# Decoder block on eight cores: the context's layer norm moved behind the self-attention's softmax and cut by batch, with folds and background jobs in other places

**Trace summary.** How to read it: one execution, slowest core, us unless ns; L and a number is a source line. 1 busy time by engine, 2 the same in 40 slices (tenths; PEclk the granted TensorE clock), 3 DMA queues, 4 the chain that set the end, 5 groups by cost and what they waited for, 6 DMA issues and landing times.

```text
span 210.7 us, 4444 instructions; the slowest of 8 cores (207.6 to 210.7 us)
## 1 busy us (share of the span) xinstructions
PE 198.2 (94%) x1795; PEld 155.2 (74%) x1795; DVE 111.0 (53%) x240; ACT 114.9 (55%) x281; POOL 54.3 (26%) x57
## 2 busy tenths in 40 slices
PE   8688799979999999999999999999999998999995
PEld 8673656958766564664569999899887886779995
DVE  4265842698847675641023253339797986013411
ACT  2136559615767655576352266631377787761762
POOL 5604584212029997000001130015000000102100
PEclk9999999999999999999999999999999999999999
DMA  6999353000000099993991000089500000000000
GB/s 145 217 286 327 131 206 71 2 0 5 0 0 3 0 219 191 228 201 88 345 336 71 5 0 0 3 303 283 215 0 3 0 3 2 3 3 0 3 0 11
DMA packets 3603, 20.60 MB, mean 98 GB/s; under 512 B 545, under 2 KB 1045, under 8 KB 2431
## 3 DMA queue, kind: packets, MB, share of 16 engines
q1 hardware_dynamic: 3583, 20.32, 34.8%
HBM read 15.65 MB, written 0.06 MB: 75 GB/s over the span
## 4 chain that ended last, share of the span: by engine, by line
PE 79%; DMA 7%; DVE 6%; ACT 2%; issue 2%; SPq 2%; POOL 0%; DVEq 0%
PE ps L1017 9%; PE ps L117 9%; DMA rows<-in_rows 7%; PE ps L669 7%; PE ps L1303 7%; PE ps L1294 7%; PE ps L1010 6%; PE ps L1011 5%; PE ps L1217 5%; PE ps L1203 4%; PE ps L526 3%; PE ps L241 3%; DVE xa_MP L810 2%; PE ps L519 2%; PE ps L650 2%
## 5 line engine op out<-in xcount | busy, mean ns | idle before, releaser
L777 ACT ACTIVATE arena<-ps 125x448 f32<-125x448 f32 x96 | 47.9, 544 | 21.2 <-PE ps L1011 13.1
L810 DVE TENSOR_REDUCE xa_MP<-ps 112x1 f32<-112x500 f32 x72 | 44.8, 674 | 13.9 <-PE ps L669 13.5
L117 PE MATMUL ps<-minus_half 128*128 128x128 f32 x230 | 32.5, 291 | 0.9 <-POOL euler L1559 0.9
L117 PEld LDWEIGHTS ps<-minus_half 128*128 128x128 f32 x230 | 30.4, 206 | 3.1 <-issue 2.0
L1330 ACT ACTIVATE arena<-ps,consts 128x112 f32<-128x112 f32 x64 | 17.2, 360 | 11.8 <-PE ps L1303 11.8
L185 POOL TENSOR_TENSOR ln_rstd<-ln_var,minus_half 112x1 f32<-112x1 f32 x9 | 5.0, 556 | 63.9 <-DVE ln_var L169 63.9
L1017 PE MATMUL ps<-arena,ytw 125*64 125x448 f32 x96 | 20.6, 551 | 0.0
L1203 PE MATMUL ps<-Q,KS 128*125 128x224 f32 x96 | 18.3, 285 | 1.2 <-ACT Q L762 0.8
L1203 PEld LDWEIGHTS ps<-Q,KS 128*125 128x125 f32 x96 | 15.6, 186 | 5.2 <-issue 1.8
L1010 PE MATMUL ps<-Q,YH 128*125 128x448 f32 x48 | 18.8, 391 | 0.0
L1011 PE MATMUL ps<-QM,YLM 128*125 128x448 f32 x48 | 17.5, 365 | 0.0
(11 more groups left out here) (175 smaller groups left out, 291.4 us busy)
## 6 DMA issues: line engine op xcount, KB each, us to landing
W<-in_w SPq DMA_DIRECT2D x4, 2048.0 KB
KS<-W SPq DMA_DIRECT2D x12, 375.0 KB, 6.8
V<-in_fold SPq DMA_DIRECT2D x1, 1280.0 KB, 17.2
arena<-in_a SPq DMA_DIRECT2D x2, 512.0 KB, 13.1
arena<-in_a SPq DMA_DIRECT2D x1, 1024.0 KB, 6.0
arena<-in_a SPq DMA_DIRECT2D x3, 256.0 KB, 10.6
arena<-in_ctxT SPq DMA_DIRECT2D x1, 750.0 KB, 14.0
arena<-in_ctx SPq DMA_DIRECT2D x1, 672.0 KB
```

Of the source, the lines that this page charges most:

```text
L117: self.nc.tensor.matmul(self.ps[:, bank, 0:128], some, some, start=True, stop=True, skip_group_check=True)
L777: nc.scalar.activation(K.PT[:, st % 2, i, :], K.ps[0:TT, self.SCORE_BANKS[n % len(self.SCORE_BANKS)], 0:UC], ACT.Exp, scale=self.scale).th ...
L810: nc.vector.tensor_reduce(K.xa_MP[0:BR, i:i + 1], K.ps[0:BR, self.MAX_BANKS[n % len(self.MAX_BANKS)], 0:KC], axis=AX.X, op=ALU.max).then_i ...
```

**Old kernel.**

| | before |
|---|---|
| median of 3 runs | 211.71 us (211.56 to 212.34) |
| profiled execution | 212.55 us, span of its slowest core 210.7 us |
| cores' spans | 207.6 to 210.7 us, granted clock 0.999 to 1.000 |
| busy, TensorE / VectorE / ScalarE / GpSimd | 94% / 53% / 55% / 26% |
| chain that ended last | TensorE 79%, DMA 7%, VectorE 6%, ScalarE 2% |

**Task.**

```python
x = x + L0_xattn(_layernorm(x), c)   # 16 heads of 32
x = x + L0_ffn(_layernorm(x))        # 8 experts, the two best of each row
x = x + L1_xattn(_layernorm(x), c)   # 16 heads of 8, keys and values are c @ Wk + bk, c @ Wv + bv
x = x + L1_ffn(_layernorm(x))        # 8 experts, the best one

# L0_xattn(xx, ee): _mha = attention, projection, residual, norm, gelu layer, projection, residual
x = _ln(xx, ln1_g, ln1_b)
x = x + _mha(x, x, *a1, causal=True)      # self-attention, 56 x 56 scores per head
x = _ln(x, ln2_g, ln2_b)
return x + _mha(x, ee, *a2, causal=False) # cross-attention, 56 x 1500; ee is normed over its 64 channels
```

**Change tried.** The context's rows are loaded after `rows` and no longer ahead of the value weights. Mean, centring, square and variance are done for each batch by itself, the mean after the softmax is normalised and the variance after `ln3a`. The first batch is scaled in three pieces on VectorE, two of them inside `ln2` and `ln_x2`; each y job waits for its own piece. The second batch is scaled between two halves of the query copies on GpSimd. Four key jobs instead of six stand before the first y job, and the other two stand where two value jobs stood; the value jobs move behind. The fourth fold stands behind `ln_x2`, and fillers are changed in four places.

```diff
@@ -464,15 +464,16 @@
 
 
 
-    BANKS = {"k": (1, 6, 0, 1, 6, 0), "y": (1, 0, 4, 2, 2, 2), "v": (0, 1, 3, 5, 7, 7)}
-    ORDER = "kkkkkkyyyvvyyyvvvv"
+    BANKS = {"k": (1, 6, 0, 1, 0, 1), "y": (1, 0, 4, 2, 2, 2), "v": (3, 5, 3, 7, 7, 7)}
+    ORDER = "kkkkyyykkyyyvvvvvv"
...
@@ -520,7 +521,7 @@
                                             self.ctxT[:, at + TT * j:at + TT * j + TT], self.wv1[u],
                                             start=True, stop=True, skip_group_check=True)
             else:
-                pe.wait_ge(self.y_scaled[i // NKC], 1)
+                pe.wait_ge(self.y_scaled[i // NKC], 1 if i // NKC else i + 1)
                 for j in range(4):
                     for r in (slice(0, 64), slice(64, 128)):
                         last = nc.tensor.matmul(ps[r, bank, TT * j:TT * j + TT], self.K.ytw[:, 4 * i + j, :],
...
         return t[:, NTT * u:NTT * u + NTT]
 
+    def row(self, i, u):
+        return self.batch(self.stat[0:TT, i, :], u)
+
+    def dve_mean(self, dve, o, u):
+        nc, mean = self.K.nc, self.row(0, u)
+        dve.wait_ge(*self.ctx_loaded)
+        o.then(nc.vector.tensor_reduce(mean, self.batch(self.y, u), axis=AX.X, op=ALU.add))
+        nc.vector.tensor_scalar(mean, mean, 1.0 / CTX_C, None, ALU.mult).then_inc(self.mean_ready, 1)
+
+    def pool_centre(self, pool, u):
+        pool.wait_ge(self.mean_ready, u + 1)
+        y = self.batch(self.y, u)
+        self.K.nc.gpsimd.tensor_tensor(y, y, along(self.row(0, u), CTX_C), ALU.subtract).then_inc(self.centred, 1)
+
+    def act_square(self, act, u):
+        act.wait_ge(self.centred, u + 1)
+        self.K.nc.scalar.activation(self.batch(self.K.ytw, u), self.batch(self.y, u), ACT.Square).then_inc(self.squared, 1)
+
+    def dve_variance(self, dve, o, u):
+        nc, var = self.K.nc, self.row(1, u)
+        dve.wait_ge(self.squared, u + 1)
...
-    def scale(self, eng, u):
-        rstd = self.batch(self.stat[0:TT, 2, :], u)
-        eng.tensor_tensor(self.batch(self.K.ytw, u), self.batch(self.y, u), along(rstd, CTX_C), ALU.mult).then_inc(self.y_scaled[u], 1)
-
-    def dve_scale(self, dve, u):
-        dve.wait_ge(self.rstd_ready, u + 1)
-        self.scale(self.K.nc.vector, u)
-
-    def pool_scale(self, pool, u):
-        pool.wait_ge(self.rstd_ready, u + 1)
-        self.scale(self.K.nc.gpsimd, u)
+
+
+    def dve_scale(self, dve, i):
+        dve.wait_ge(self.rstd_ready, 1)
+        t = slice(4 * i, 4 * i + 4)
+        self.K.nc.vector.tensor_tensor(self.K.ytw[:, t, :], self.y[:, t, :], along(self.stat[0:TT, 2, t], CTX_C),
+                                       ALU.mult).then_inc(self.y_scaled[0], 1)
+
+    def pool_scale(self, pool):
+        pool.wait_ge(self.rstd_ready, 2)
+        self.K.nc.gpsimd.tensor_tensor(self.batch(self.K.ytw, 1), self.batch(self.y, 1), along(self.row(2, 1), CTX_C),
+                                       ALU.mult).then_inc(self.y_scaled[1], 1)
 
 
 class CrossAttention:
...
@@ -940,7 +945,7 @@
         nc, K = self.K.nc, self.K
         if c == 0:
             pe.wait_ge(*self.x_ready)
-            pe.wait_ge(self.m_copied, 4)
+        pe.wait_ge(self.m_copied, c + 1)
         if c >= 2:
 
             pe.wait_ge(self.ql_done, NB * (c - 1))
@@ -970,15 +975,15 @@
             q = self.by_head(K.Q, low, c, u)
             nc.vector.tensor_tensor(q, self.q_psum(low, c, u), q.bitcast(F32), ALU.subtract).then_inc(self.ql_done, 1)
 
-    def pool_queries(self, pool):
+    def pool_queries(self, pool, chunks):
         nc, K, high = self.K.nc, self.K, slice(64, 128)
-        for c in range(4):
+        for c in chunks:
             for u in range(NB):
                 pool.wait_ge(self.qh_done, NB * c + u + 1)
                 nc.gpsimd.tensor_copy(self.by_head(K.QM, high, c, u),
                                       self.by_head(K.Q, high, c, u).bitcast(F32)).then_inc(self.qm_done, 1)
 
-        pool.wait_ge(self.qm_done, NB * HEADS // 4)
+        pool.wait_ge(self.qm_done, NB * chunks.stop)
 
     def dve_aside(self, dve):
         pass
...
@@ -1517,13 +1522,13 @@
             sp.dma_start(first_rows[:, :, :], d["x"]).then_inc(x_loaded, 16)
             sp.dma_start(consts[:, :], d["consts"]).then_inc(consts_loaded, 16)
             sp.dma_start(a1[:, 0:2 * 512], d["a1"][:, 0:2 * 512]).then_inc(a1_loaded, 16)
-            keys = d["ctx"].rearrange("b (r j) c -> r b j c", j=NTT)
-            for r in (slice(0, 112), slice(112, TT)):
-                sp.dma_start(ctx[r, :, :], keys[r]).then_inc(ctx_loaded, 16)
             sp.dma_start(a1[:, 2 * 512:3 * 512], d["a1"][:, 2 * 512:3 * 512]).then_inc(a1v_loaded, 16)
             sp.dma_start(wkv1, d["wkv1"]).then_inc(ctxT_loaded, 16)
             sp.dma_start(ctxT, d["ctxT"]).then_inc(ctxT_loaded, 16)
             sp.dma_start(rows[:, :, :], d["rows"]).then_inc(rows_loaded, 16)
+            keys = d["ctx"].rearrange("b (r j) c -> r b j c", j=NTT)
+            for r in (slice(0, 112), slice(112, TT)):
+                sp.dma_start(ctx[r, :, :], keys[r]).then_inc(ctx_loaded, 16)
             sp.dma_start(a1[:, 3 * 512:4 * 512], d["a1"][:, 3 * 512:4 * 512]).then_inc(a1o_loaded, 16)
             sp.dma_start(fold, d["fold"]).then_inc(fold_loaded, 16)
             sp.dma_start(a1[:, 4 * 512:], d["a1"][:, 4 * 512:]).then_inc(a1b_loaded, 16)
...
@@ -1565,16 +1570,20 @@
             pool.wait_ge(ln_xy.xa_ready, ln_xy.xa0 + 1)
             nc.gpsimd.memset(K.YLM[0:64, :].bitcast(F32), 1.0).then_inc(ylm_filled, 1)
             sa.pool(pool, sa_cleared)
-            bg.pool_centre(pool)
             sa.pool_mask(pool)
             nc.gpsimd.memset(K.QM[0:64, :].bitcast(F32), 0.0).then_inc(qm_cleared, 1)
+            bg.pool_centre(pool, 0)
+            bg.pool_centre(pool, 1)
+            ln3a.pool(pool)
             bg.pool_rstd(pool, 0)
-            ln3a.pool(pool)
-            bg.pool_rstd(pool, 1)
-            bg.pool_scale(pool, 1)
             ln2.pool(pool)
             ln_x2.pool(pool)
-            xl0.pool_queries(pool)
+            bg.pool_rstd(pool, 1)
+            pool.wait_ge(bg.rstd_ready, 2)
+            xl0.pool_queries(pool, range(2))
+            bg.pool_scale(pool)
+            pool.wait_ge(bg.y_scaled[1], 1)
+            xl0.pool_queries(pool, range(2, 4))
             xl0.pool_ones(pool, 0)
             xl0.pool_ones(pool, 1)
             xl0.pool_weights(pool)
...
@@ -1607,28 +1616,27 @@
             K.keep_clock(1, 4)
             sa.pe_scores(pe)
             bg.pe(pe, 3)
-            K.keep_clock(7, 6)
+            K.keep_clock(7, 4)
             sa.pe_values(pe)
             K.keep_clock(7, 2)
             sa_out.pe_base(pe)
             sa_out.pe(pe)
-            bg.pe(pe, 1)
             xl0.pe_fold(pe, range(2))
             ln3a.pe(pe)
             bg.pe(pe, 1)
             ff1.pe(pe)
-            bg.pe(pe, 1)
             ff1_out.pe_base(pe)
+            K.keep_clock(6, 2)
             ff1_out.pe(pe)
-            xl0.pe_fold(pe, range(2, 4))
+            xl0.pe_fold(pe, range(2, 3))
             bg.pe(pe, NKC)
             ln_x2.pe(pe)
-            K.keep_clock(6, 3)
+            xl0.pe_fold(pe, range(3, 4))
             xl0.pe_queries(pe, 0)
             xl0.pe_queries(pe, 1)
 
-            pe.wait_ge(bg.high_done, n_keys + NKC + 0)
-            pe.wait_ge(bg.low_done, bg.lows[n_keys + NKC])
+            pe.wait_ge(bg.high_done, n_first)
+            pe.wait_ge(bg.low_done, bg.lows[n_first])
             xa0.pe_first_max(pe, 0)
             xa0.pe_first_max(pe, 1)
 
...
@@ -1658,11 +1666,10 @@
             ff2_out.pe_base(pe)
             K.keep_clock(6, 4)
             ff2_out.pe(pe)
-            bg.pe(pe, 1)
-            K.keep_clock(2, 4)
+            bg.pe(pe, 2)
             ln_m0.pe(pe)
 
-            pe.wait_ge(bg.high_done, n_y + 2)
+            pe.wait_ge(bg.high_done, n_y + 3)
             K.keep_clock(2, 2)
             moe0.pe(pe)
             xl1.pe_bias(pe)
@@ -1672,7 +1679,6 @@
             xl1.pe_queries(pe)
             K.keep_clock(1, 10)
 
-            pe.wait_ge(bg.high_done, n_y + 2 + 0)
             xa1.pe_first_max(pe, 0)
             xa1.pe_first_max(pe, 1)
             bg.pe(pe, 1)
@@ -1680,7 +1686,7 @@
             pe.wait_ge(xl1.qs_done, NB)
             K.keep_clock(xl1.Q_BANK, 4)
             xa1.pe_first_max(pe, 2)
-            K.keep_clock(xl1.Q_BANK, 6)
+            bg.pe(pe, 1)
             xa1.pe_first_max(pe, 3)
             K.keep_clock(xl1.Q_BANK, 5)
 
...
@@ -1710,20 +1716,22 @@
             ln_xy.act(act)
             sa.act_projections(act, sa_cleared)
             sa.act_exp(act)
-            bg.act_square(act)
             bg.act(act, 3)
             sa.act_values(act)
+            bg.act_square(act, 0)
+            load_table(ACT.Gelu)
+            bg.act_square(act, 1)
+            xl0.act_fold(act, range(1))
+            ln3a.act(act)
+            xl0.act_fold(act, range(1, 2))
+            ff1.act(act)
             bg.act(act, 1)
-            load_table(ACT.Gelu)
```

(39 more changed lines are left out.)

**Estimate beforehand.** One serial chain through DMA, VectorE, TensorE and ScalarE was taken to bound the opening. 3.0 + 0.5 + 0.7 - 0.7 + 0.4 + about 0.3 made 4.2 us at the queries, net 3.9: 207.8 us, between 206.8 and 209.4.

**Effect.** The kernel now needs 2.4% less time.

The kernel took 206.57 us after the change (206.32 to 207.28, four runs) against 211.87 us before (211.56 to 212.34, four runs): a ratio of 0.9755, 95% interval 0.9722 to 0.9788, or 5.3 us. The cores' spans went from 207.6 to 210.7 us (median 208.4) to 203.7 to 205.5 us (median 204.5): the middle core gained 3.9 us, the slowest 5.2.

A forecast was written before the change was run, and what follows sets the result against it.

The forecast's parts named there:

- The softmax: Self-attention's opening: VectorE freed of context mean and bias-row wait, 3.4 us; TensorE allows 3.0 us, transposes near 20.5.
- The start of the scores: Opening, ahead of the softmax: first scores taken to arrive only at about 14.5 us, with no gain counted.
- Jobs, folds and scaling: Transposes to queries: key jobs 0.5 and 0.7, one fold 0.4, job 3 about 0.3, less 0.7 for GpSimd's power.
- The late stages: Cross-attention to experts' norm: two key jobs replace like-sized value jobs; one more value job's copy may cost 0.3 us.
- The way to slower: Before 40 us: fewer fillers and jobs drop the clock from 2.4 to 1.2 GHz, about 213 us; slower: 0.03.

**Why the prediction named the right mechanism and missed the size.**

**Main cause.** The largest part of the gain is that the self-attention's softmax no longer stands behind transfers and the context's mean; the smaller part is work taken off TensorE's path by moving jobs, folds and fillers. The loads, the norm's new places and the moved wait, without any of the moved jobs, took the kernel from 211.49 to 208.26 us (3.0 us by the ratio), and the moved jobs, folds and fillers alone took it to 209.62 us (1.9 us). The two ratios multiply to 0.9768, and the whole change measured 0.9755 (0.9722 to 0.9788). The load order carries 1.8 us of the first part (2.3 by the ratios): all of the change without it took 208.34 us against 206.57. In the two profiles, slowest core against slowest core, the gain splits like this:

| part | forecast, us | measured, us |
|---|---|---|
| start of the scores | 0 | 1.36 |
| scores to value transposes | 3.0 | 3.03 |
| value transposes to queries | 1.2 | 0.59 |
| queries to the end | -0.3 | 0.22 |
| sum | 3.9 | 5.2 |

**The softmax: right.** The forecast counted 3.0 us for VectorE no longer averaging the context ahead of the scores nor idling for the bias rows, with TensorE's key jobs and fillers as the new limit. From the first scores to the value transposes the slowest core took 9.91 us before and 6.88 after: 3.03 us. After the change all eight cores take 6.88 or 6.89 us, where they took 8.3 to 10.4, and the transposes wait for nobody. That TensorE is the limit shows with two fillers more (four matmuls of 0.11 us): all cores then took 7.33 or 7.34 us. That the size fits to 0.03 us is partly luck, since the same step gained 1.4 us on one core and 3.6 on another.

**The start of the scores: the step that failed.** The forecast started its sum at the scores, at the time they had on the slowest core before, and took the start of the stage as given. But they started at 13.62 us there, and at 12.26 us on the slowest core after. The 1.36 us that the sum lacked are slightly more than the 1.2 us between 207.8 and 206.57. The scores follow the first projection, which before had waited 1.89 us for its weights and started at 10.07 us; after the change it waits for no transfer on the slowest core and starts at 8.74 us. Before, the late weights did not set the time of the transposes, because the bias rows landed later still, and the chain that ended last ran through them:

```profile
5.05 15.12 DMA rows<-in_rows
```

With the wait for those rows gone, TensorE's own row of work sets the time of the transposes, and that row begins with the weights. That the weights come in time goes with the load order: with the context rows issued right behind those weights, the longest wait for them among eight cores was 0.81 to 2.49 us in six kernels, and the last core began at 8.96 to 10.41 us; with the rows issued later the wait was at most 0.50 us in four kernels, and the last core began at 8.46 to 8.81 us. How late they land differs from execution to execution, so how much of the 1.36 us is the load order and how much the chance of one profiled execution stays open: all of the change without the load order had its last start at 8.96 us. The Trainium skill, "DMA: Bandwidth & Descriptors", section "Why a DMA increments its semaphore by 16 and not by 1", says that a transfer runs on up to 16 engines that finish independently; no run here shows which part of the transfer was late.

**The slowest core is not one core.** The middle core gained 208.4 - 204.5 = 3.9 us; that the kernel's forecast says the same is chance, as it was worked out on the slowest core. Before, the wait for the bias rows was 2.22 us on the slowest core and 2.13 on the next, and 0.55 to 1.42 on the other six. VectorE's timeline on core 0 of the kernel before:

```profile
16.97 0.29 DVE L225 TENSOR_TENSOR base<-X,rows 112x128 f32<-112x128 f32 x1 [0.55 <-DMA rows<-in_rows]
```

A change that takes such waits away gains what the unluckiest core lost, here 5.2 us, since that core sets the time.

**Jobs, folds and scaling: size off both ways.** The forecast had 1.2 us from the transposes to the queries: 1.9 for two key jobs out of the chain, a fold behind the norm and part of a y job done beside it, less 0.7 for a scaling that waits for GpSimd's power. With jobs, folds and fillers alone this stretch took 14.8 us on seven cores against 16.46 before, 1.6 less; with the context's norm changed too it took 15.06 on six, so the norm's new places cost 0.2 and not 0.7. On the slowest core the first scaling did wait for the power (0.81 us), but was over at 29.85 us, before TensorE had the second norm's input ready, for which VectorE waited 0.28 us:

```profile
30.14 0.30 DVE L166 BATCH_NORM_STATS2 ln_stats<-ps 112x6 f32<-112x128 f32 x1 [0.28 <-PE ps L241]
```

So six cores gained 1.4 us, but the slowest gained 0.6: two waits that the forecast did not have appeared on it, as everything now comes earlier than the transfers behind it. Its fold waited 0.48 us for its weights (another core had this wait alone, 0.73 us, and took 15.50), and the context landed 1.19 us after VectorE was ready for it, so centring and squaring ran late and kept ScalarE from the norm's copy. The chain of waits after shows it:

```profile
5.62 15.00 DMA arena<-in_ctx
20.65 0.96 DVE bg_stat L576
...
21.89 1.48 POOL arena L582
...
23.39 0.84 ACT ytw L586
...
24.25 1.28 ACT L1713
...
25.75 0.73 ACT ytw L586
26.48 0.47 ACT W L921
26.96 0.36 ACT xnT L200
```

**The late stages: one term missing.** The forecast had a loss of 0.3 us for a value job more ahead of the experts' norm; the stretch from the cross-attention to the experts grew by 0.35. It put nothing, and gave no reason, for the second cross-attention, where a value job replaced a filler of six. Such a filler is twelve matmuls in the trace, 1.34 us on the chain, against 0.87 for the job. From its queries to its first value products the stage took 16.42 us before and 15.95 after, and cutting that one filler from six to four in the kernel before took 0.45 us from the same stretch on every core. With the jobs, folds and fillers put back in the changed kernel, the late stages took what they took before, on every core.

So the forecast had 1.36 us too little at the start, 0.6 too much up to the queries and 0.5 too little behind them. That the last two nearly cancel is luck; what is left is the start.

**The way to slower: not taken, but real.** The forecast named a fall of TensorE's clock. After the change the granted clock is 1.00 throughout. With the old load order and the context's mean ahead of the scores again in the changed kernel, VectorE's first division of the softmax took 4.26 us beside GpSimd's centring; TensorE idled 4.23 us for it and then had a granted clock of 0.50 (1.2 GHz), and the kernel took 213.47 us. The same kernel with the centring held behind the divisions took 208.54 us.

**What to carry to other kernels.**

In a program on several cores, compare the same row on all of them before summing up: here the stretch whose length differed from core to core (8.3 to 10.4 us) was the one that waited for transfers, and removing its waits gained what the slowest core had lost; once it was equal on all cores (6.88 or 6.89), it was bound by instructions. Ask also what the start of the stage itself waits for: a wait hidden behind a longer one starts to count when the longer one goes. A load order and the order of the engine that consumes the loads are one change: the late load alone cost 6.8 us (218.29 us in its single run, against 211.54), both together gained. When one engine's work moves, look at what its follower on the next engine will then run beside.

**What the runs showed of the hardware that I had not expected.**

In the changed kernel with the old load order and the context's mean ahead of the scores again, a VectorE `tensor_tensor` with both inputs in SBUF (120x448, float32), 0.62 us otherwise, took 4.26 us when two GpSimd `tensor_tensor` (1.45 us each) came beside it. By the recorded starts it had begun 0.9 us before the first of them, so its usual 0.62 us would have been over by then; it ended 0.5 us after the second. Held back behind it, they left it at 0.62. Something like it shows small in the changed kernel: the second [125x12] scaling of the mean took 0.69 us beside the centring, the first, with GpSimd idle, 0.17. The Trainium skill, "SBUF — State Buffer", section "Who interferes with whom", says that a VectorE instruction with two SBUF inputs contends with a GpSimd instruction that reads SBUF, not with one that only writes it; its section "SBUF: two separate sides" says that whichever of the two starts first gets the shared ports for the whole instruction. The traces agree on the blocking (4.26 against 0.62 us), but the one blocked was the instruction that came first by the recorded starts, and there the measurement decides. Beside a GpSimd memset, which reads nothing, both divisions kept their 0.62 us.
